# Attention and quantised FFN on 8 cores: copies of FFN rows in another buffer, an earlier LN of the first tiles, and another order of merges

### What does this kernel compute?

```python
x = x + attn(layernorm(x))          # x: (8, 4096, 1024), one of the 8 per core
x = x + ffn(layernorm(x))

def attn(y):                        # 16 heads of 64, linear attention
    q, k, v = split(y @ W_qkv.T)
    q, k = exp(-0.5 * q**2), exp(-0.5 * k**2)
    kv, k_sum = einsum('bhnd,bhne->bhde', k, v), k.sum(axis=2)
    z = 1 / (einsum('bhnd,bhd->bhn', q, k_sum) + 1e-6)
    return einsum('bhnd,bhde,bhn->bhne', q, kv, z) @ W_proj.T + b_proj

def ffn(y):                         # y and weight rounded to FP6 (E2M3) in blocks of 32,
    return quant(y) @ quant(weight).T + bias        # one scale for each block
```

### What does the change do?

Three edits. The copies of the FFN rows (ffc) lie in lnT, in the columns of tiles 0 to 3, and the copy of tile 26 no longer waits for the last Q transpose. At the start the statistics of a tile are computed before the scaling of the tile before it, the transposes of tile 4 stand within the K matmuls of the first four tiles, and the load of tile 4 stands ahead of the last piece of the K weights. The merges run in pairs with one Q half behind each pair, and VectorE evicts merges 3, 5 and 7 in place of 5, 6 and 7.

```diff
     def ffc(n):
-        return wv[:, (n % 2) * 2048:(n % 2 + 1) * 2048].bitcast(F32)
+        return lnT[:].bitcast(F32).rearrange("p (c i) -> p c i", c=8)[:, :, 128 * (n % 2):128 * (n % 2 + 1)]
...
-    BY_ACT = 5
+    MCV = (3, 5, 7)
     def merged(e, c):
-        if c < BY_ACT:
-            e.wait_ge(mca, c + 1)
+        if c in MCV:
+            e.wait_ge(mcv, MCV.index(c) + 1)
         else:
-            e.wait_ge(mcv, c + 1 - BY_ACT)
+            e.wait_ge(mca, sum(k not in MCV for k in range(c + 1)))
... tensor_program
             for n in range(FIRST):
                 kv_group("k", 1, n, range(4 * i, 4 * i + 4))
-        tr_ln(FIRST)
+                if i == 1 and n == 1:
+                    tr_ln(FIRST)
...
         transposes(kvbd, ("kv", 0))
+        q_half(3)
         e.wait_ge(ksd, 1)
...
-        q_half(3)
...
-        for c in range(4):
+        for c in range(0, 8, 2):
             merge(c)
-        q_half(4)
-        for c in range(4, 8):
-            merge(c)
-        q_half(5)
+            merge(c + 1)
+            q_half(4 + c // 2)
         for n in range(NT - 2):
-            if n + 3 < NT:
+            if 0 < n < NT - 3:
                 q_half(2 * n + 6)
                 q_half(2 * n + 7)
... vector_program
-        for n in range(HEAD):
+        stats1(0)
+        for n in range(1, FIRST):
             stats1(n)
-            if n > FIRST:
+            norm1(n - 1)
+        norm1(FIRST - 1)
+        stats1(FIRST)
+        norm1(FIRST)
+        for n in range(FIRST + 1, HEAD):
+            if n == FIRST + 1:
+                evict_ln(FIRST)
+            stats1(n)
+            if n > FIRST + 1:
                 evict_ln(n - 1)
             norm1(n)
...
         normaliser(0)
-        for c in range(BY_ACT, 8):
+        for c in MCV:
             e.wait_ge(mcm, c + 1)
             e.tensor_copy(wk_chunk(c), merge_bank(c).rearrange("p (h k) -> p h k", h=2)).then_inc(mcv, 1)
-        normaliser(1)
+            if c == 5:
+                normaliser(1)
         normaliser(2)
... scalar_program
+        rstd1(0)
         for n in range(FIRST):
-            rstd1(n)
+            if n + 1 < FIRST:
+                rstd1(n + 1)
             evict_ln(n)
...
-        q_exp(3)
-        for c in range(4):
-            merge_evict(c)
+        merge_evict(0)
+        merge_evict(1)
+        q_exp(3)
+        merge_evict(2)
         q_exp(4)
-        for c in range(4, BY_ACT):
-            merge_evict(c)
+        merge_evict(4)
         q_exp(5)
+        merge_evict(6)
+        q_exp(6)
+        q_exp(7)
         def copy_ffn(n):
             e.wait_ge(fmm, 2 * n + 2)
-            if n == NT - 6:
-                e.wait_ge(qtr[3], 16 * (NT // 4))
             if n == NT - 4:
                 e.wait_ge(rsp, 1)
-            e.activation(ffc(n), ffo(n), AF.Copy, bias=0.0).then_inc(fcp, 1)
+            e.activation(ffc(n), ffo(n).rearrange("p (c i) -> p c i", c=8), AF.Copy,
+                         bias=0.0).then_inc(fcp, 1)
... gpsimd_program
         for i in range(4):
+            if i == 3:
+                load_x(FIRST)
             e.dma_start(out=wk[:, 2048 * i:2048 * (i + 1)],
                         in_=wk_d[:, i // 2, 2048 * (i % 2):2048 * (i % 2 + 1)]).then_inc(wk_s[i], 16)
-        for n in range(FIRST, HEAD):
+        for n in range(FIRST + 1, HEAD):
             load_x(n)
```

More of the change, by code:

```diff
@@ L411, in proj @@
                 else:
-                    merged(e, BY_ACT - 1)
+                    merged(e, 6)
                     merged(e, 7)
@@ L806, in scalar_program @@
             k_half(0, n)
+        rstd1(4)
         k_half(1, 0)
-        rstd1(4)
         k_half(1, 1)
+        rstd1(5)
         k_half(1, 2)
-        rstd1(5)
         k_half(1, 3)
         for n in range(FIRST, HEAD):
-            k_half(0, n)
             if n + 2 < HEAD:
                 rstd1(n + 2)
+            k_half(0, n)
             k_half(1, n)
@@ L920, in add_ffn @@
             e.wait_ge(fcp, n - NT + 7)
-            e.tensor_tensor(xs2(n), xs2(n), ffc(n), ALU.add).then_inc(rsp, 1)
+            x = xs2(n).rearrange("p (c i) -> p c i", c=8)
+            e.tensor_tensor(x, x, ffc(n), ALU.add).then_inc(rsp, 1)
         for n in range(NT + 1):
```

### What does the profiler show before the change?

One profiled execution on the slowest core, in us unless ns is written; L12 is line 12 of the kernel. 1 busy time (PEld: TensorE's weight loads), 2 busy tenths in 40 slices (PEclk: granted clock), 3 DMA queues, 4 the chain that ended last, 5 costly groups with the idle time before them and its releaser, 6 DMA issues.

```text
span 635.6 us, 9643 instructions; the slowest of 8 cores (630.1 to 635.6 us)
## 1 busy us (share of the span) xinstructions
PE 591.1 (93%) x2928; PEld 273.4 (43%) x2928; DVE 452.9 (71%) x637; ACT 292.9 (46%) x561; POOL 228.1 (36%) x125
## 2 busy tenths in 40 slices
PE   1889999999999999979899999999999999999186
PEld 1344554544444454434344444444444444444033
DVE  3253547665765766347988898988989898888456
ACT  2463013343333334356655555555656464645142
POOL 3100000000000000027774747575757565666253
PEclk9989999999999999989999999999999999999699
DMA  8963409689799655034344555556555555453314
GB/s 189 232 109 133 133 8 194 149 183 198 145 200 193 162 114 163 18 87 162 63 138 128 171 133 167 133 166 130 169 132 167 142 157 149 150 161 104 67 45 170
DMA packets 116738, 89.23 MB, mean 140 GB/s; under 512 B 101200, under 2 KB 101200, under 8 KB 116432
## 3 DMA queue, kind: packets, MB, share of 16 engines
q1 hardware_dynamic: 113664, 76.56, 44.2%
q0 software_dynamic: 3024, 12.06, 10.9%
HBM read 55.57 MB, written 16.78 MB: 114 GB/s over the span
## 4 chain that ended last, share of the span: by engine, by line
PE 82%; DVE 8%; DMA 3%; DVEq 3%; issue 2%; ACT 2%; ACTq 1%; SPq 0%
PE att L372 16%; PE mm L372 16%; PE mm L395 15%; PE att L416 15%; PE ffp L431 14%; PE ffp L381 2%; DVE y L603 1%; DVEq L598 1%; DVE tr L597 1%; DMA lnT<-ln_tm 1%; PE tr L358 1%; DVE tr L678 1%; DVE vt L674 1%; DVEq L673 1%; DMA xr<-x 1%
## 5 line engine op out<-in xcount | busy, mean ns | idle before, releaser
L909 POOL TENSOR_TENSOR wv_sb<-wv_sb,zr 128x1024 bf16<-128x1024 bf16 x32 | 60.8, 1901 | 193.9 <-DVE zr L682 193.9
L431 PE MATMUL ffp<-wd_sb,ln_tm 128*128 128x512 bf16 x464 | 106.6, 383 | 16.5 <-ACT wv_sb L848 13.7
L395 PE MATMUL mm<-wq_sb,lnT 128*128 128x512 bf16 x512 | 117.3, 382 | 0.0
L416 PE MATMUL att<-wk_sb,wv_sb 128*128 128x512 bf16 x512 | 115.7, 379 | 1.6 <-DVE xr L696 1.6
L372 PE MATMUL mm<-wk_sb,lnT 128*128 128x512 bf16 x448 | 105.3, 387 | 1.9 <-DVE lnT L610 1.4
L372 PE MATMUL att<-wv_sb,lnT 128*128 128x512 bf16 x448 | 101.5, 379 | 0.0
L589 DVE CAST vt<-att 128x512 bf16<-128x512 f32 x56 | 38.6, 690 | 70.1 <-PE att L372 70.1
L905 POOL TENSOR_TENSOR xr<-xr,kt 128x1024 f32<-128x1024 f32 x32 | 75.6, 2363 | 15.4 <-ACT l L798 15.4
L431 PEld LDWEIGHTS ffp<-wd_sb,ln_tm 128*128 128x128 bf16 x464 | 44.1, 98 | 76.7 <-issue 28.8
L416 PEld LDWEIGHTS att<-wk_sb,wv_sb 128*128 128x128 bf16 x512 | 50.0, 98 | 62.2 <-issue 2.1
L395 PEld LDWEIGHTS mm<-wq_sb,lnT 128*128 128x128 bf16 x512 | 50.3, 98 | 60.7 <-issue 1.3
(11 more groups left out here) (97 smaller groups left out, 665.8 us busy)
## 6 DMA issues: line engine op xcount, KB each, us to landing
xr<-x SPq DMA_DIRECT2D x57, 512.0 KB, 4.2
out<-xr SPq DMA_DIRECT2D x31, 512.0 KB, 2.9
l<-wf SPq DMA_DIRECT2D x8, 512.0 KB, 5.0
xr<-x POOLq DMA_DIRECT2D x7, 512.0 KB, 9.1
wk_sb<-wk POOLq DMA_DIRECT2D x4, 512.0 KB, 15.4
wv_sb<-wv POOLq DMA_DIRECT2D x2, 1024.0 KB, 18.7
wq_sb<-wq POOLq DMA_DIRECT2D x4, 512.0 KB, 7.4
xr<-wp POOLq DMA_DIRECT2D x4, 512.0 KB, 7.5
```

The lines of the kernel that those rows point to most:

```text
L395: m = e.matmul(mm[h], lnT_tile(c, n), w_cols(wq, c, 512 * h), start=(c == 0), stop=(c == 7))
L416: m = e.matmul(mm[2 + g], qT(n)[:, 128 * c:128 * (c + 1)], w_half(wk, c, g), start=(c == 0), stop=(c == 7))
L431: m = e.matmul(kvp[g], xdT(n)[:, 128 * c:128 * (c + 1)], w_cols(wd, c, 512 * g), start=(c == 0), stop=(c == 7))
L909: e.tensor_tensor(heads(qtm(n)), heads(qtm(n)), zs(n).broadcast_to([128, 16, 64]), ALU.mult).then_inc(qzd, 1)
```

### How long did it take before?

| | before |
|---|---|
| median of 3 runs | 642.29 us |
| profiled execution, time | 637.09 us |
| its span on the slowest core (core 7) | 635.6 us |
| spans of the 8 cores | 630.1 to 635.6 us |
| granted TensorE clock, by core | 0.984 to 0.989 |
| TensorE matmuls busy | 591.1 us (93%) |
| VectorE / ScalarE / GpSimd busy | 452.9 / 292.9 / 228.1 us |
| chain that ended last: TensorE | 82% |

### What happened to the run time?

The edit saved 3.4% of the run time.

The changed kernel takes 618.17 us (617.32 to 621.77, four runs) beside 640.43 us (637.19 to 645.13, four runs) of the kernel before. The ratio is 0.9658, 95% interval 0.9581 to 0.9734, so 21.9 us less, 17.0 to 26.8. The two profiled executions differ by 637.09 - 617.72 = 19.4 us; the kernel before scatters more from run to run. All ratios are of undisturbed executions: those in which one die took over 1% longer than the other at a lower granted clock, or which took over 1.5% longer than the fastest of the same kernel, are left out.

The account below looks back on a forecast made before the run. TensorE was taken to bound the kernel, through its idle time at start, merges and tail and the half clock behind it. 11 + 4 + 4 = 19 us less, from 642.3 to 623 us, 8 in 10 between 616 and 632.

Parts of the forecast that it names:

- The sum: Whole kernel: 11 us from the tail, 4 from the start and 4 from the merges, 19 together, from 642.3 to 623 us.
- The tail, forecast 11: Last row tiles: proj(31) starts when the last Q transpose lands, about 600.3 and not 611.92 us; 11.6 at most, counted 11.
- The 0.6 us set aside for a lower clock: Tail: a new 3 us pause in front of proj(31) may lower the clock, so 11 us counted of 11.6 at most.
- The start, forecast 4: First 56 us: of 5.1 us of later waits for normalised tiles and the half-clock matmuls, 4 us come back.
- the arrival of the weights as the limit: Start: the arrival of weights limits any gain beyond the 4 us expected back.
- the first wait of 10.1 us: Start: of 15.2 us waiting for normalised tiles, the 10.1 us for the first tile stays.
- The merges, forecast 4: 262 to 300 us: idle time and low clock cost about 6 us; Q halves behind pairs cover evictions, 4 counted.
- the last eviction on VectorE would stand behind a normaliser: Merges: the last DVE eviction now stands behind a normaliser, so 4 us counted of about 6.
- That little would be given back: Stages between the changed parts: TensorE is full there, so little of the gain should be given back.

### Why the prediction held, and where it did not

The kernel works on 32 row tiles; proj(n) and FFN n are the matmuls of the projection and of the FFN for tile n, a Q half is half the Q matmuls of a tile, and the Q transpose of tile n must land before proj(n).

The main cause of the faster kernel is the wait that the change took from the copy of FFN row 26. That wait alone was 13.7 us of idle TensorE: the copy ran only when the last Q transpose had landed, though its data had long been there. With the copies moved and the wait dropped, and nothing else changed, the kernel took 0.980 of its old time (12.7 us less, interval 8.6 to 16.6); with the wait alone put back into the changed kernel the ratio to the old kernel went from 0.966 to 0.986.

*The sum.* Forecast were 19 us less and 623 us; measured were 618.17 us, 19.4 us less between the profiled executions and 21.9 (17.0 to 26.8) in the ratio. The sum was right against the profiles, and in part by luck: the start and the tail gave 1.0 and 0.5 us more than forecast, the merges 1.5 less. Of the 5 us between 623 and 618.17, about 2 are its base: it was taken from a median of 642.29 us of three runs, which with a fourth run became 640.43.

*The tail, forecast 11.* proj(31) was to start when the last Q transpose lands, 16.2 us after proj(29) if the traced times of VectorE's quantising stay. In the kernel before, proj(29) and the FFN matmuls behind the copy stand so (timeline):

```profile
584.08 3.62 PE L416 MATMUL att<-wk_sb,wv_sb 128*128 128x512 bf16 x16
601.42 5.45 PE L431 MATMUL ffp<-wd_sb,ln_tm 128*128 128x512 bf16 x16 [13.72 <-ACT wv_sb L848]
```

In the changed kernel proj(31) starts 16.2 us after proj(29) on all eight cores, from 27.7 in the median: 11.5 us. The 0.6 us set aside for a lower clock were not needed on the slowest core. FFN 27 did run at half clock there (5.30 us for 16 matmuls, 3.61 at full clock), but behind it TensorE has to wait for the last Q transpose anyway, 1.68 us there and 3.38 us on core 4, where FFN 27 had full clock. The lower clock was paid out of a wait. Only on core 6 did the half clock fall on proj(31) itself (4.97 us).

*The start, forecast 4.* It was to come from statistics a tile ahead and from the transposes of tile 4 among the K matmuls, with the arrival of the weights as the limit. The first Q half starts 5.0 us earlier, 4.1 with the start alone changed (ratio 0.994, interval 0.989 to 0.998). The forecast also took the first wait of 10.1 us as fixed. It grew to 11.2, because VectorE now does the statistics of tile 1, and waits for its load, before it scales tile 0. That cost little, because the weights are the limit there, as forecast: the first of the four pieces of the K weights lands only at 15.05 us (chain of waits), and the first K matmul, which waits 0.7 us for it, starts at 15.29 us, 14.95 in the kernel before.

```profile
3.40 11.65 DMA wk_sb<-wk
```

The gain comes behind it. K matmuls in the kernel before (timeline): tiles 2 and 3 with the first piece of the weights, the first two tiles with the second piece, tile 4:

```profile
22.18 3.24 PE L372 MATMUL att<-wk_sb,lnT 128*128 128x512 bf16 x8
...
25.25 1.89 PE L372 MATMUL mm<-wk_sb,lnT 128*128 128x512 bf16 x8
...
38.34 3.40 PE L372 MATMUL mm<-wk_sb,lnT 128*128 128x512 bf16 x8 [1.45 <-DVE lnT L610]
```

and in the changed kernel, with the first transpose ahead and the transpose of tile 4 among the K matmuls:

```profile
11.19 1.01 PE L359 MATMUL tr<-ident,ln_tm 128*128 128x128 bf16 x8 [11.19 <-DVE ln_tm L582]
...
20.09 1.03 PE L373 MATMUL att<-wk_sb,lnT 128*128 128x512 bf16 x4
...
22.38 1.89 PE L373 MATMUL mm<-wk_sb,lnT 128*128 128x512 bf16 x8
...
31.02 0.61 PE L359 MATMUL tr<-ident,ln_tm 128*128 128x128 bf16 x8
...
33.19 1.89 PE L373 MATMUL mm<-wk_sb,lnT 128*128 128x512 bf16 x8
```

The second piece of the K weights begins 2.9 us earlier (25.25 to 22.38), partly since this core of the kernel before still ran at half clock for part of the eight matmuls from 22.18 us (3.24 us, 1.89 at full clock); on its other seven cores the second piece begins at 23.8 to 24.2 us. K of tile 4 begins 5.2 us earlier (38.34 to 33.19; 4.4 in the median of the cores), since its pause is gone. The slow matmuls behind that pause (3.40 us for eight, 1.89 at full clock) are gone too: in the kernel before, four cores had a granted clock of 0.72 from 36 to 42 us and reached the first Q half at 263.1 to 263.6 us, the other four had 1.00 and reached it at 260.1 to 261.1; in the changed kernel all eight have 1.00 there. Of TensorE's clock the Trainium skill says ("TensorE: Matmul & The Clock Gate", Part 1) that the slow state is the default and that activity lifts it; the traces agree with that in direction, by the 3.40 us behind a pause and 1.89 us without one.

*The merges, forecast 4.* A Q half behind each pair of merges was to cover their evictions. The stretch from the first Q half to proj(0) shrank by 3.8 us in the median, to 20.9 on all cores. That the last eviction on VectorE would stand behind a normaliser was right: proj(0) waits 1.6 us for it.

*That little would be given back* is the step that missed. The forecast had TensorE full behind the merges. But proj(0) to proj(2) went from 13.8 to 15.1 us in the median, longer on five of eight cores, because proj(1) waits for its Q transpose: the chain of waits gives that transpose 7.91 us on the profiled core, 3.0 before. It now stands behind four loads of x, 512 KB each, that are still running when it is issued. With the transpose issued ahead of those loads the wait of proj(1) vanished on all eight cores, and about half of the loss came back at proj(2) (14.5 us in the median, 13.8 without loss). So the merges are worth some 2.5 us and not 4. In the changed kernel the last of the four loads took 7.4 to 8.7 us on the five cores that lost time and 6.6 to 7.1 on the other three; why it took longer on some cores stays open. On the order in the queue the Trainium skill says ("DMA: Bandwidth & Descriptors", Queues, rings and completion order) that each DMA engine takes the descriptors of a ring in ring order; the trace agrees, as these loads and transposes are issued by the same engine (SyncE), and on the profiled core the last load landed 6.8 us after proj(0) started and the transpose behind it 8.7 us.

The three parts add up, as far as the intervals tell. The copies alone, the start alone and the merges alone gave 0.980, 0.994 and 0.994; the product is 0.968, inside the interval of the whole (0.958 to 0.973). From proj(2) to proj(29) nothing was lost: 281.1 us before, 281.2 after.

### What carries over to other kernels?

A buffer that is reused may carry a wait that has nothing to do with the data in it: look at the longest single wait, ask which of its conditions came last, and whether another room would lack that condition. To price such a step, follow the path to the next thing that will hold the same engine (here the last Q transpose, 16.2 us behind proj(29)); the gain is the distance to that, not the length of the wait. A stage that gets faster issues its transfers closer together, so look at which small transfer then stands behind large ones in its queue.

### What did the runs show of the hardware?

The same pause did not cost the same on every core. In the changed kernel all eight cores wait about 2.2 us in front of FFN 27; behind it six run its 16 matmuls at half clock (5.30 us behind a wait of 2.18 us on core 5) and two at full clock (3.61 us behind a wait of 2.15 us on core 4). In the kernel before, the merges split the cores in this way: 25.4 to 25.7 us to proj(0) on four cores, whose granted clock was 0.81 from 273 to 282 us, and 24.0 on the four that had 1.00 there. In the changed kernel all eight agree within 0.1 us.

The clock can also fall while TensorE is busy. With the start alone changed, the four cores of one die had a granted clock of about 0.81 for some 6 us behind proj(0), without any wait, and lost 1.1 to 1.3 us there; the four cores of the other die lost nothing. A difference of this size between two profiled executions should be looked for in the granted clock before it is put down to a queue.
